# Word-for-word float32r copies of hs as transpose operands, and an earlier convolution of batch 1

**Profiler page.** One profiled execution on the slowest core, in us unless ns is written; L12 is line 12 of the kernel. 1 busy time (PEld: TensorE's weight loads), 2 busy tenths in 40 slices (PEclk: granted clock), 3 DMA queues, 4 the chain that ended last, 5 costly groups with the idle time before them and its releaser, 6 DMA issues. The chain is left out here.

```text
span 1602.5 us, 28361 instructions
## 1 busy us (share of the span) xinstructions
PE 1581.2 (99%) x10364; PEld 1339.7 (84%) x10364; DVE 1164.3 (73%) x1991; ACT 1195.3 (75%) x2300; POOL 823.7 (51%) x506
## 2 busy tenths in 40 slices
PE   8999999999999999999999999999998999999999
PEld 7788888888888888888888888888886788888887
DVE  6877667676776767667676766767677888888874
ACT  4575688888888888888888888888888544454441
POOL 2253377676767767676776767677677000000000
PEclk9999999999999999999999999999999999999999
DMA  3022345455464554546455454545546843344411
GB/s 128 27 92 67 120 158 188 175 162 201 150 205 153 186 176 166 197 153 200 155 184 179 161 202 152 204 152 183 180 158 232 303 157 118 128 153 158 158 53 53
DMA packets 125913, 253.40 MB, mean 158 GB/s; under 512 B 8784, under 2 KB 44752, under 8 KB 123600
## 3 DMA queue, kind: packets, MB, share of 16 engines
q1 hardware_dynamic: 125776, 251.59, 46.6%
HBM read 212.76 MB, written 38.80 MB: 157 GB/s over the span
## 5 line engine op out<-in xcount | busy, mean ns | idle before, releaser
L60 PE MATMUL bank<-x_hi,w_hi 128*128 128x512 f32 x1152 | 462.4, 401 | 0.0
L62 PE MATMUL bank<-x_hi,w_lo 128*128 128x512 f32 x1152 | 449.8, 390 | 0.0
L61 PE MATMUL bank<-x_lo,w_hi 128*128 128x512 f32 x1152 | 448.8, 390 | 0.0
L263 DVE SCALAR_TENSOR_TENSOR hs<-bank,par,hs 128x511 f32<-128x511 f32 (+2 forms) x384 | 287.1, 748 | 176.3 <-ACT hs L255 167.2
L889 ACT ACTIVATE em<-rows,cs_tok 128x128 f32<-128x128 f32 x1024 | 311.9, 388 | 3.3 <-DMA rows<-cs_rows 3.3
L1039 POOL TENSOR_TENSOR cg<-grow,c_ch 128x768 f32<-128x768 f32 x128 | 295.2, 2325 | 3.6 <-DMA grow<-cs_grow 3.6
L158 POOL TENSOR_TENSOR w_lo<-w_raw,w_hi 128x1024 fp32r<-128x1024 f32 x73 | 224.2, 3072 | 105.3 <-ACT w_hi L154 105.2
L62 PEld LDWEIGHTS bank<-x_hi,w_lo 128*128 128x128 f32 x1152 | 216.5, 188 | 46.4
L61 PEld LDWEIGHTS bank<-x_lo,w_hi 128*128 128x128 f32 x1152 | 217.2, 189 | 40.8 <-issue 0.5
L60 PEld LDWEIGHTS bank<-x_hi,w_hi 128*128 128x128 f32 x1152 | 217.1, 188 | 40.4 <-issue 0.5
L1030 POOL TENSOR_TENSOR xw<-xd,to_end 128x384 f32<-128x384 f32 x128 | 103.9, 832 | 258.3 <-DVE xd L957 258.3
(11 more groups left out here) (177 smaller groups left out, 2637.7 us busy)
## 6 DMA issues: line engine op xcount, KB each, us to landing
rows<-cs_rows SPq DMA_DIRECT2D x128, 512.0 KB, 5.3
grow<-cs_grow SPq DMA_DIRECT2D x128, 384.0 KB, 7.1
w_raw<-w_pairs SPq DMA_DIRECT2D x73, 512.0 KB, 4.9
gated<-yg SPq DMA_DIRECT2D x128, 256.0 KB, 6.2
g_raw<-gated SPq DMA_DIRECT2D x15, 2048.0 KB, 8.1
cb<-w_out SPq DMA_DIRECT2D x16, 1024.0 KB, 5.0
x_plus_ffn<-m_sb SPq DMA_DIRECT2D x8, 256.0 KB, 2.0
acc<-x_plus_ffn SPq DMA_DIRECT2D x1, 2048.0 KB, 10.5
```

Of the source, the lines that this page charges most:

```text
L60: pe.matmul(out, a_hi, b_hi, start=first, stop=False)
L61: pe.matmul(out, a_hi, b_lo, start=False, stop=False)
L62: return pe.matmul(out, a_lo, b_hi, start=False, stop=last)
L263: dve.scalar_tensor_tensor(dst[:, back:], bank[:, 0:SEQ - back], now[:, TAPS - 1 - back:TAPS - back], dst[:, back:], ALU.mult, ALU.add).th ...
```

**Starting point.**

| what | value |
|---|---|
| median of three runs | 1605.83 us |
| the profiled execution's own time | 1604.24 us |
| its span in the trace | 1602.5 us |
| TensorE busy | 1581.2 us (99%) |
| ScalarE busy | 1195.3 us (75%) |
| VectorE busy | 1164.3 us (73%) |
| GpSimd busy | 823.7 us (51%) |
| transfers, queue q1 | 251.59 MB, 46.6% of 16 engines |
| granted TensorE clock | 0.997 of full speed |

**Reference program.**

```python
proj = hidden_states @ in_proj_w.T
gate, hBC, dt = jnp.split(proj, [INTER, INTER + CONV_DIM], axis=-1)
...
hBC = jax.nn.silu((xc + conv_b[None, :, None]).transpose(0, 2, 1))   # xc: 4-tap convolution over tokens
hs, Bx, Cx = jnp.split(hBC, [INTER, INTER + G * N], axis=-1)
...
X = (hs * dt[..., None]).reshape(b, nchunk, CH, H, P)
...
Y_diag = jnp.einsum('bclsh,bcshp->bclhp', M, X)
...
states = jnp.einsum('bclhn,bclhp->bchpn', B_decay, X)
...
Y_off = jnp.einsum('bclhn,bchpn->bclhp', Cc, prev_states) * sdo[..., None]
y = (Y_diag + Y_off).reshape(b, L, H, P) + D_res
xg = scan_out * jax.nn.silu(gate)
```

**Modification.** SyncE copies each batch's hs, after its silu, to a second buffer declared float32r, and the identity once to a float32r `unit`; both transfers view the float32r side as float32, so the words are copied unchanged. The transposes read these buffers, write their PSUM bank in a float32r view, and wait for the transfer instead of the silu. VectorE convolves batch 1 before it mixes batch 1, and ScalarE does the silu of hs for both batches ahead of the silus of the gate.

```diff
+                unit = sb("unit", [P, P], F32R)
+                hs_words = sb("hs_words", [P, BATCH, SEQ], F32R)
+                unit_loaded = sem("unit_loaded")
+                words_loaded = [sem(f"words_loaded{b}") for b in range(BATCH)]
...
+                    def words(t, b):
+
+                        u = t * 2 + b
+                        after(sp, "hs_ready", u)
+                        after(sp, "hs_turned", u - 2)
+                        sp.dma_start(hs_words[:, b].bitcast(F32), hs[:, t % 2, b]).then_inc(words_loaded[b], 16)
+
+                    sp.dma_start(unit[:].bitcast(F32), ident[:]).then_inc(unit_loaded, 16)
+                    for b in range(BATCH):
+                        words(0, b)
...
                         if n < TILES:
                             for b in range(BATCH):
                                 growth(n, b)
+                            for b in range(BATCH):
+                                words(n, b)
                         if n + 2 <= TILES:
                             load_pair(sp, G + n + 2)
...
                     def turn_hs(t, b):
                         u = t * 2 + b
-                        after(pe, "hs_ready", u)
+                        pe.wait_ge(words_loaded[b], (t + 1) * 16)
                         after(pe, "prev_steps", u - 2)
                         for c in range(NC):
-                            last = pe.transpose(turn_bank[b][:, c], hs[:, t % 2, b, bass.ts(c, CH)], ident[:])
+                            last = pe.transpose(turn_bank[b][:, c].bitcast(F32R), hs_words[:, b, bass.ts(c, CH)], unit[:])
                         last.then_inc(s["hs_turned"], 1)
...
+                    pe.wait_ge(unit_loaded, 16)
...
-                            silu_hs(act, n, n % 2, 0)
+                            for b in range(BATCH):
+                                silu_hs(act, n, n % 2, b)
                         for b in range(BATCH):
                             silu_gate(n - 1, b)
                         if n < TILES:
-                            silu_hs(act, n, n % 2, 1)
                             exp_table()
...
-                        mix(n - 1, 1)
                         if n < TILES:
                             conv(dve, n, n, 1)
+                        mix(n - 1, 1)
```

**After the run.** New time over old: 1.1685, so slower.

The change made the kernel slower: 1876.12 us median (1873.98 to 1880.3) against 1605.91 us in the same comparison, a ratio of 1.1685 (95% interval 1.1667 to 1.1702), so 270 us more. The profiled execution spans 1873.9 us; the mean granted TensorE clock fell from 0.997 to 0.934 of full speed.

A forecast was written before the change was run, and what follows sets the result against it. It took TensorE to bound the repeated stage, at 16.5 us a tile. To the time before it added 63 x 1.75 = 110 us, faster transposes included, and a few microseconds at the start: about 1718 us, range 1645 to 1770.

The forecast's parts named there:

- The direction and the cause of the wait: Copies before batch 1's transposes: queued just ahead of the weight load, landing after TensorE wants them; slower, chance 0.83.
- the price of the wait: Repeated tiles: about 1.75 us lost per tile, faster transposes included, not fading; 63 x 1.75 = 110 us.
- The wait itself: Batch 1's transposes: second copy lands near 812.5, wanted at 810.65, so they end near 812.8 instead of 811.06.
- the 3.7 us that the sum contains for them: Start of the repeated stage: a few microseconds added to the 110 us of the tiles.
- The gain: Eight transposes per tile, 0.85 us: float32r halves them, 27 us over 64 tiles; nothing is possible too.
- the case without a wait: Transposes: copies land by 810.2, no wait, half the transposes' time saved, 1579 us; faster had chance 0.12.
- The earlier convolution of batch 1: VectorE: convolution moves to 804.30, batch 1's mix would end near 807.8, which should be early enough.

**Why the prediction was wrong.**

The main cause of the slowdown is the wait of TensorE for the copies of hs, with the fall of its clock that the wait brings. With every copy kept but each read one tile later, so that TensorE never waits in the repeated tiles, the kernel took 1598.55 us instead of 1876.12.

- **The direction and the cause of the wait were right.** The prediction said that the copies stand behind other transfers in the one queue and land after TensorE wants them. They landed 6.1 us after issue (median). With the copies issued ahead of the growth rows they landed in 3.6 us and the kernel took 1647.12 us.
- **The step that failed first is the price of the wait.** The prediction counted 1.75 us per tile, as if TensorE went on at full clock. In the trace after, the granted clock is 1.00 up to the wait and 0.50 in the projection behind it (907.6 to 910), and the stretch from the transposes to the chunk states takes 1.6 us longer in 55 of the 60 tiles 2 to 61: 89 us. Eight matmuls that keep TensorE at work during the wait, with results nobody reads, brought the time from 1876.12 to 1788.91 us and the clock to 0.992. The Trainium skill, "TensorE: Matmul & The Clock Gate", section "HAM oscillation — how this bites in real kernels", tells of waits for transfers after which each next stretch of matmuls starts at half rate; by that rule a repeated wait costs more than its length. The trace agrees, with 0.50 behind waits of 1.6 to 3.2 us, though not behind every one.
- **The wait itself was mis-sized.** Without the clock's part, a middle tile grew by 2.65 us (20.635 - 16.50 - 89/60), not 1.75. The forecast fits the second half, where waits are mostly 1.6 to 1.9 us; in the first half they are mostly 2.4 to 3.2 us. The forecast read the backlog from two tiles of the kernel before, where the weight load lands 4.7 us after its issue, and took it for all tiles; this miss is some 54 us (60 x 0.90). Earlier in the same trace, from 280 to 314, the load lands a microsecond later:

```profile
w_raw<-w_pairs SPq DMA_DIRECT2D x3, 512.0 KB, 5.7
```

- **The last two tiles were overlooked.** There 2 MB of output weights in one, and 1 MB of gated output read back in the other, stand ahead of the copies: the waits are 7.12 and 5.45 us, and the two periods are 16 us longer than before, 12.5 us over two times 1.75 (the clock's part in them included). The start and the first period took 7.1 us more than before, 3.4 us over the 3.7 us that the sum contains for them.
- Together: 1718 + 89 + 54 + 12.5 + 3.4 = 1876.9 us, against 1876.12 measured. The clock alone does not explain the miss: with the eight matmuls in the wait, and so nearly without the clock's part, 1788.91 us is still above the range, which ended at 1770.
- **The gain was overestimated.** The prediction's estimate was that float32r halves the 0.85 us of transposes. In the kernel without waits, the stretch from the transposes to the chunk states takes 6.23 us instead of 6.40, so 0.17 us per tile, 11 us in all. The 1579 us that the prediction gave for the case without a wait could not have been reached by this.
- **The earlier convolution of batch 1 was judged rightly** as no obstacle: it remained in the kernel of 1598.55 us, whose tiles repeat every 16.33 us without a wait on TensorE.

**What to carry to other kernels.**

A transfer put between two engines costs what is in the queue ahead of it; read the backlog at the moment of issue, and in the first, middle and last part of a loop. If the engine that bounds the kernel waits in every repetition, price not only the gap but also the clock behind it: here 147 us of waits brought 89 us more at the lower clock. A copy needed soon has to stand ahead of transfers needed later, or be made a repetition earlier; here the whole gain to be had was 0.17 us per tile.

**What the runs showed of the hardware that was not expected.**

- Added work can shorten a kernel: eight float32r matmuls of 512 columns in each wait made the changed kernel 87 us faster (1876.12 to 1788.91), since TensorE's next projection then ran at full clock.
- Waits of like length had different effects: in the changed kernel, a wait of 1.64 us at 1007.60 was followed by 6.59 us from the transposes to the states, and one of 1.63 us at 1168.13 by 8.20 us. With float32 copies, a wait of 2.92 us at 478.74 was followed by 6.63 us. With the copies ahead of the growth rows, waits of up to 1.16 us ahead of the transposes in the first half, and one of 1.71 us between the transposes of batch 0 and batch 1 (842.29), left the clock at 1.00. So the length of the wait alone does not decide; what else does was not tried.
- float32r transposes of 128x128 are faster than float32 ones, but not by half: without waits, a group of eight takes 0.87 us in the records, against 1.09 us before, and a tile is 0.17 us shorter.
